# Delta rule on half-size blocks and array tiles, and instructions in a new order, in an eight-core kernel

## The chip, the cores and the metric

The kernel runs on the 8 cores of one Trainium2 chip, two dies of four cores. Each core takes 8 of the 64 sequences, 16 tokens each, so 128 rows, and computes the whole network for them; the cores exchange nothing. The metric is the device time in microseconds of the slowest core. All data and products are float32.

## The reference, cut to what matters

The network is a tokenizer and four layers, each an attention-like block and a mixture of experts, with a residual and a layer norm around each. The change touches the tokenizer's end, the first layer, the gated linear attention of the second (a1), the delta rule of the fourth (a3) and the experts of the fourth (f3). What a3 computes (cut; 8 heads, head size 64):

```python
k = _ln(_mlp(x, Mk_W2, Mk_W1, False), normk_g, normk_b)
v = _mlp(x, Mv_W2, Mv_W1, False)
q = _ln(x @ Wq.T, normq_g, normq_b)
eta = softplus(_mlp(x, Meta_W2, Meta_W1, False)) * 0.1
alpha = sigmoid(_mlp(x, Malpha_W2, Malpha_W1, False))
v_hat = _mlp(v, Mvh_W2, Mvh_W1, True)
def step(mem, inp):                  # once for each of the 16 tokens
    y_t = einsum('bhvk,bhk->bhv', mem, q_t)
    kn = k_t / maximum(norm(k_t), 1e-12)
    err = einsum('bhvk,bhk->bhv', mem, kn) - vh_t
    decay = a4 * eye - e4 * (kn[:, :, :, None] * kn[:, :, None, :])
    mem = einsum('bhvk,bhkl->bhvl', mem, decay) - e4 * (err[:, :, :, None] * kn[:, :, None, :])
    return (mem, y_t)
return out @ out_W.T + out_b
```

Before it, in order: the tokenizer is a masked product of 5000 inputs with a weight of 16 x 5000 x 128, 41 MB a core, followed by a two-way attention (a0); f0 is 8 experts of 128 x 512 and 512 x 128, of which two have a gate, and each result passes a layer norm of its own; a1 has three branches (linear attention with a forget gate, attention over 32 slots, attention over 64 knowledge rows) mixed by a softmax of three; f3 is 16 routed and 2 shared experts.

## The kernel before, in words

Each engine has one program, written by hand in order; there is no planner. Engines wait for each other by semaphores. `o.tell(ins, name)` counts a result on its semaphore, `done(name, n)` is waited for, `o.step` and `tell_step` also make the engine itself wait until the instruction has ended, and `begin` and `end` split such a wait, so that something else can run between. The table `LINES` lists, for each semaphore that is shared, the results in the order in which they are told. Every matmul goes through the helper `mm` (L181).

**Tokenizer.** The weights come in 4 groups of 13 pieces of 3 chunks (the last piece as 3 single chunks), through 8 slots in the tensor `big`, by SyncE's queue (L228). VectorE multiplies each piece by its mask (L265); TensorE multiplies it on four column tiles of 32 columns. While group g streams, group g - 1 goes through a0, one step after each piece: `a0_hidden_pe` and `a0_hidden_dve` (i is the piece's number in the group). `a0_natb_pe` puts a bias in three banks, `a0_pick_pe` picks sums, and `a0_ratio_dve` (L578, L579) divides them. For the third group the pick stands at i = 9, the ratio at i = 10 and the biases for the last group at i = 11. `keep_warm(n, to)` is n products of the identity with itself whose result nobody reads. Group 3 goes through `a0_pe` and `a0_dve` with nothing to stream beside it.

**f0.** `up_pe` and `down_pe` are the two products of an expert (L181), three ups ahead. VectorE sums the result (L901), takes moments (L902, L903), ScalarE makes 1/sqrt, POOL subtracts the mean and multiplies gamma (L922, L923), and `weigh` (L886, L890) multiplies by the gate and adds to the residual `hN`, two experts later. Buffers `zb`, `zt`, `zst` have 2, 3 and 3 places.

**a1.** About 60 small instructions on 128 columns. The longest path is forget gate, scan, hat, sl, num, normalisation `wn`, its transpose `wT`, `wln`, product `wo`.

**a3.** The 16 steps are done at once: a matrix for each head and sequence, 16 by 16, strictly lower triangular, is kept in 128 by 128 block-diagonal matrices (8 sequences of 16 rows), and (I + N)^-1 is applied by doubling: squaring N gives powers, and each power is applied. The 8 heads are handled as two halves x = 0 and 1, four heads b each. `full[x]` holds the decay factors spread over blocks (`spread`, L1883), `mt[x]` is N, the tensor `nu3[x]` holds N transposed (128 columns) and the vectors u (64 columns) for each head. `by_heads` makes k by k and k by q products, `turn` and `turn_back` transpose, `square` multiplies N by (N | u), `power_act` copies the power, `state` adds to u (L1912), `query` makes the query matrix `pt[x]`, `fourth` applies the fourth power and the eighth, and a last group of products gives y. Four matmuls stand in each of turn, turn_back, square and fourth. ScalarE copies 512 columns at a time, VectorE multiplies and adds 512.

**f3.** As f0, on 18 experts with 7 weight slots, three ups ahead; the load of expert x waits until `down` of expert x - 7 is done.

Of the kernel before, what the change touches and what calls it, by code (L numbers as in the profile page):

```python
# [34 lines left out]
def pack_columns():  # L35
# [18 lines left out]
    l3 = [("a3_cw", 128, 4), ("a3_cb", 128, 1), ("a3_kvea2", 128, 256), ("a3_wq", 128, 512), ("a3_k1", 64, 512),  # L54
# [93 lines left out]
def build(nc, a, out):  # L148

    ctx = ExitStack()  # L150
    with ctx:
# [130 lines left out]
        def tok_pe(pe, o):  # L282
            pe.wait_ge(*done("tokx_spread"))
            for u, (g, c0, n) in enumerate(pieces):
# [18 lines left out]
                if u >= 12 and u - first_piece[g] < (8 if g == GROUPS - 1 else CHUNKS * GC):  # L303
                    keep_warm(2, bank(0 if u - first_piece[g] < 2 else tok_bank(g + 1), 0, 128))
# [536 lines left out]
        def f0_pe(pe, o):  # L841
# [3 lines left out]
            for x in range(3):  # L845
                up_pe(pe, o, x)
# [1389 lines left out]
```

## Time and profile before

| | us |
|---|---|
| runs, median (lowest to highest of 3) | 358.07 (356.87 to 359.44) |
| the profiled execution, its own time | 356.49 |
| its span, slowest core (core 0) | 354.6 |
| spans of all cores | 350.2 to 354.6 |
| TensorE busy | 303.9 (86%) |
| VectorE busy | 217.8 (61%) |
| ScalarE busy | 145.6 (41%) |
| POOL busy | 29.1 (8%) |
| DMA, bytes moved | 76.95 MB |
| of the chain that ended last: TensorE | 62% |
| of it: DMA | 16% |
| of it: VectorE | 13% |

The span runs from the first to the last instruction of a core; the time of a run also holds what lies around it. Stages of core 0, by the moments that start a layer norm: the tokenizer and a0 end at 162.5, f0 at 184.7, a1 at 198.6, the second layer's experts at 244.4 with the mamba block, its convolutions and experts at 279.9, a3 at 315.1, and f3 with the store fills the rest. "busy" counts overlapping records once. PEld is TensorE's loading of weights, beside PE.

### The profile page before, as it was taken

Reading aid. Unit: us, or ns where it says so; the run is one execution under the profiler, and the core shown is the slowest. Engines: PE = TensorE matmul, PEld = TensorE weight load, DVE = VectorE, ACT = ScalarE, POOL = GpSimd, SP = SyncE. Lnnn points to the kernel's source line nnn. Section 1 sums busy time; section 2 is a strip of 40 time slices with the busy share of each in tenths; the row PEclk is TensorE's granted clock in tenths of the full one; section 3 lists DMA queues with packets and bytes.
Section 4 is the critical chain, followed back from the end, with each engine's and each line's share of the span. In section 5 each row is a group of like instructions: output and inputs, shape, how many; then the busy total and the mean of one; then the engine's idle time right before and its main releaser. Section 6 shows DMA issues by size and latency. Waiting matters only on the chain.

```text
span 354.6 us, 7655 instructions; the slowest of 8 cores (350.2 to 354.6 us)
## 1 busy us (share of the span) xinstructions
PE 303.9 (86%) x3105; PEld 246.1 (69%) x3105; DVE 217.8 (61%) x465; ACT 145.6 (41%) x416; POOL 29.1 (8%) x57
## 2 busy tenths in 40 slices
PE   0335679996999998999998899998999998999996
PEld 0223457574747755748986798478989867989896
DVE  0355688877977896435486674894687764335122
ACT  2000003411331261153846426853679275338562
POOL 2000000000000000003450032270000000000000
PEclk9999978999589999689999999999999999999999
DMA  7999999999999999992560069950036700003970
GB/s 197 331 342 339 333 345 341 337 297 338 348 340 332 328 338 317 331 355 97 156 218 1 2 177 309 342 224 0 2 118 211 266 1 0 2 0 108 289 256 10
DMA packets 16165, 76.95 MB, mean 217 GB/s; under 512 B 1793, under 2 KB 2433, under 8 KB 15490
## 3 DMA queue, kind: packets, MB, share of 16 engines
q1 hardware_dynamic: 16130, 76.47, 65.6%
q8 instruction: 24, 0.39, 0.5%
q14 instruction: 11, 0.09, 0.1%
HBM read 76.39 MB, written 0.07 MB: 216 GB/s over the span
## 4 chain that ended last, share of the span: by engine, by line
PE 62%; DMA 16%; DVE 13%; ACT 4%; issue 3%; SPq 1%; POOL 0%; DVEq 0%; ACTq 0%
PE banks L181 60%; DMA big<-tok_w 15%; DVE big L265 3%; DMA wslot<-ffn 2%; DVE big L1439 1%; SPq L228 1%; DVE stat L313 1%; ACT big L537 1%; PE banks L350 0%; DVE xN L328 0%; DVE big L1421 0%; DVE zst L902 0%; DVE xT L333 0%; DVE zb L901 0%; ACT hid L800 0%
## 5 line engine op out<-in xcount | busy, mean ns | idle before, releaser
L265 DVE TENSOR_TENSOR big<-big,weights 128x1536 f32<-128x1536 f32 (+1 forms) x54 | 90.5, 1697 | 36.4 <-DMA big<-tok_w 35.6
L181 PE MATMUL banks<-weights 128*128 128x128 f32 (+5 forms) x616 | 90.5, 357 | 0.5 <-ACT weights L537 0.4
L181 PE MATMUL banks<-big,side 128*32 128x128 f32 x1248 | 55.6, 323 | 37.0 <-DVE big L265 37.0
L181 PEld LDWEIGHTS banks<-weights 128*128 128x128 f32 (+2 forms) x616 | 65.5, 187 | 25.2 <-issue 23.7
L181 PEld LDWEIGHTS banks<-big,side 128*32 128x32 f32 x1248 | 37.8, 127 | 49.5 <-DVE big L265 31.9
L309 ACT ACTIVATE stat<-stat,eps 128x1 f32<-128x1 f32 x11 | 3.2, 295 | 87.6 <-DVE stat L314 87.6
L181 PE MATMUL banks<-wslot,hid 128*128 128x128 f32 x280 | 36.8, 276 | 0.8 <-DVE zN L832 0.5
L181 PEld LDWEIGHTS banks<-wslot,hid 128*128 128x128 f32 x280 | 33.8, 192 | 1.3 <-ACT big L804 0.6
L181 PE MATMUL banks<-xT,wslot 128*128 128x128 f32 x240 | 31.4, 278 | 0.8 <-DMA wslot<-ffn 0.4
L181 PEld LDWEIGHTS banks<-xT,wslot 128*128 128x128 f32 x240 | 28.7, 192 | 1.7 <-issue 1.1
L181 PE MATMUL banks<-big 128*128 128x128 f32 (+4 forms) x150 | 25.9, 327 | 1.8 <-DVE big L1889 0.7
L181 PEld LDWEIGHTS banks<-big 128*128 128x128 f32 (+2 forms) x150 | 19.8, 184 | 7.4 <-issue 4.5
L832 DVE SCALAR_TENSOR_TENSOR hN<-banks,gate,hN 128x128 f32<-128x128 f32 x27 | 9.5, 351 | 23.6 <-PE banks L181 23.0
L537 ACT ACTIVATE weights<-banks 128x1024 f32<-128x1024 f32 x14 | 13.9, 1023 | 22.0 <-PE banks L181 22.0
L800 ACT ACTIVATE hid<-banks,weights 128x128 f32<-128x128 f32 x72 | 20.0, 374 | 7.0 <-PE banks L181 7.0
L916 POOL TENSOR_TENSOR big<-weights,xN 128x1024 f32<-128x1024 f32 x1 | 2.4, 2350 | 161.1 <-DVE xN L328 161.1
L181 PE MATMUL banks<-big,weights 128*128 128x128 f32 (+5 forms) x104 | 13.4, 298 | 0.5 <-ACT big L537 0.2
L181 PEld LDWEIGHTS banks<-big,weights 128*128 128x128 f32 (+5 forms) x104 | 10.7, 165 | 3.3 <-issue 1.8
L800 ACT ACTIVATE big<-banks,weights 128x128 f32<-128x128 f32 x40 | 11.3, 364 | 3.2 <-PE banks L181 3.2
L823 DVE SCALAR_TENSOR_TENSOR hid<-banks,nb,big 128x128 f32<-128x128 f32 x40 | 11.3, 344 | 1.3 <-ACT big L804 1.0
L181 PE MATMUL banks<-weights,big 128*128 128x128 f32 (+5 forms) x40 | 9.3, 349 | 1.5 <-DVE big L1122 1.1
L181 PE MATMUL banks<-xpad,weights 128*128 128x128 f32 x82 | 9.9, 275 | 0.5 <-ACT xpad L1534 0.5
(379 smaller groups left out, 359.6 us busy)
## 6 DMA issues: line engine op xcount, KB each, us to landing
big<-tok_w SPq DMA_DIRECT2D x51, 768.0 KB, 15.2
wslot<-ffn SPq DMA_DIRECT2D x31, 512.0 KB, 5.8
wslot<-ffn SPq DMA_DIRECT2D x8, 384.0 KB, 4.3
side<-ffn SPq DMA_DIRECT2D x5, 512.0 KB, 4.6
weights<-pack SPq DMA_DIRECT2D x1, 2387.5 KB, 16.1
weights<-pack SPq DMA_DIRECT2D x1, 2387.0 KB, 18.5
weights<-pack SPq DMA_DIRECT2D x1, 2310.5 KB, 21.3
weights<-tok_m SPq DMA_DIRECT2D x1, 1728.0 KB, 14.8
```

The source lines that it names most:

```text
L181: return nc.tensor.matmul(o, l, r, start=start, stop=stop, skip_group_check=True, **kw)
L228: sp.dma_start(dst, src).then_inc(S[name], 16)
L265: o.tell(V.tensor_tensor(w, w, m.unsqueeze(2).to_broadcast([128, n, ET, D]), ALU.mult), "tok_masked")
L309: o.step(A.activation(dst, var, ACT.Ln, bias=eps[:, 0:1]))
L313: o.step(V.bn_stats(st, src))
L537: o.tell(A.activation(ex_of(g, cc), PS[:, b0 * 512:(b0 + 2) * 512], ACT.Exp), "a0_exp")
L800: last = A.activation(dst[:, f * 128:(f + 1) * 128], up(x, f), func, bias=W(name, 4 * e + f, 4 * e + f + 1), scale=-1.0 if k == 2 else 1.0)
L823: last = V.scalar_tensor_tensor(out=hid_slot(x)[:, at], in0=up(x, f), scalar=nb2[:, 4 * e + f:4 * e + f + 1], in1=exp_slot(x)[:, at], op0= ...
L832: o.tell_step(V.scalar_tensor_tensor(out=sink, in0=result(x), scalar=g[:, e:e + 1], in1=sink, op0=ALU.mult, op1=ALU.add), "ffn_sum")
L916: o.tell(Q.tensor_tensor(xb[:, :, :], W("f0_b2").rearrange("p (e d) -> p e d", d=D), xN[:, :].unsqueeze(1).to_broadcast([128, 8, D]), ALU. ...
L1439: o.tell(V.tensor_tensor_scan(quarter(dA[c], q), quarter(dA[c], q), bank(4 + q), 0.0, ALU.mult, ALU.add), "a2_scan")
```

## The change

In a3 the block-diagonal matrices are kept as two blocks of 64 by 64, one in rows 0 to 63 and one in rows 64 to 127, side by side in 64 columns: `full`, `mt`, `pt`, `mw` have 256 columns instead of 512, and `nu3` 128 for each head instead of 256. Products run on the array tiles (0, 0) and (64, 64), written to the two halves of one bank's partitions; `by_heads` uses all four 64 by 64 tiles; y uses tiles (64h, 64x) and writes the two h to different banks. Transposes on the tiles are products with the identity. s is computed by two products of 128 columns instead of four of 64, k by two halves of 256 columns on row tile 64, and v's first product moves behind g. The order of all engines in a3 and a1 is new, x = 1 now goes before x = 0. In the tokenizer the ratio of the third group moves to `a0_dve`, biases move, and keep_warm grows. f0 gives POOL the gate and has one more buffer of each kind; f0 and f3 run two ups ahead.

```diff
@@ token stage @@
-                    keep_warm(2, bank(0 if u - first_piece[g] < 2 else tok_bank(g + 1), 0, 128))
+                    keep_warm(3 if u - first_piece[g] < 4 else 2, bank(0 if u - first_piece[g] < 2 else tok_bank(g + 1), 0, 128))
+        def a0_kvb_pe(pe, g):
+            if g:
+                pe.wait_ge(*done("a0_ratio", g))
             mm(bank(7, 0, 128), ones1[:, :], natb[:, 128:256], True, False)
...
             elif i == 9 and g == GROUPS - 2:
                 a0_pick_pe(pe, o, g)
-            elif i == 11 and g == GROUPS - 2:
-                pe.wait_ge(*done("a0_ratio", g + 1))
                 a0_natb_pe(pe)
                 mm(bank(4, 0, 384), ones1[:, :], natb[:, 256:640], True, False)
...
-            elif i == (10 if g == GROUPS - 2 else 11):
+            elif i == 11 and g < GROUPS - 2:
                 a0_ratio_dve(dve, o, g)
...
             a0_xc_dve(dve, o, g)
+            a0_ratio_dve(dve, o, g - 1)
@@ f0 (f3 likewise: first + 2, x + 2) @@
-            for x in range(3):
+            for x in range(2):
                 up_pe(pe, o, x)
             for x in range(8):
-                if x + 3 < 8:
-                    up_pe(pe, o, x + 3)
+                if x + 2 < 8:
+                    up_pe(pe, o, x + 2)
...
-                o.step(Q.tensor_scalar(zt[:, x % 3], zb[:, x % 2], zst[:, x % 3, 6:7], None, ALU.subtract))
+                pool.wait_ge(*done("gates", 1))
+                o.step(Q.tensor_scalar(zt[:, x % 4], zb[:, x % 3], zst[:, x % 4, 6:7], gate[:, x:x + 1], ALU.subtract, ALU.mult))
...
-                if x >= 2:
-                    added = o.begin(weigh(x - 2, added))
+                if 2 <= x <= 5:
+                    added = weigh(x - 2, added)
...
+                if x == 5:
+                    added = weigh(4, added)
+            for x in range(5, 8):
+                added = weigh(x, added)
@@ a1, VectorE @@
             dve.wait_ge(*done("a1_en"))
+            o.step(V.tensor_tensor(hat[:, 128:256], qk[:, 128:256], en, ALU.mult))
...
+            dve.wait_ge(*done("a1_vcopy"))
             o.step(V.tensor_reduce(sm1[:, 0:4], x3_, AX_X, ALU.max))
...
+            n = o.begin(V.tensor_tensor(sIn, sIn, gS, ALU.mult))
             dve.wait_ge(*done("a1_rstd"))
             o.tell(V.tensor_scalar(wn, wn, sm1[:, 26:27], sm1[:, 28:29], ALU.subtract, ALU.mult), "a1_wn")
+            o.end(n)
+            o.tell(V.tensor_tensor(sIn, sIn, xT[:, :], ALU.add), "a1_sin")
@@ a3 @@
+        def halves(to, left, right, n=64):
+
+            for b in range(4):
+                for h in range(2):
+                    r = slice(64 * h, 64 * h + 64)
+                    last = mm(PS[r, to * 512 + b * n:to * 512 + (b + 1) * n], left[r, b], right[r, b], tile_position=(64 * h, 64 * h))
+            return last
...
+            o.tell(mm(bank(0, 0, 128), W("a3_vkae2", 0, 128), x3), "a3_svk")
+            o.tell(mm(bank(1, 0, 128), W("a3_vkae2", 128, 256), x3), "a3_sae")
+            pe.wait_ge(*done("a3_silu"))
+            for h in range(2):
+                o.tell(mm(bank((3, 5)[h], 0, 256), sk, W("a3_vk1", h * 256, (h + 1) * 256)[64:128], tile_position=(64, 0)), "a3_k")
...
+            by_heads((5, 6), kT, "a3_g")
+            mm(bank(4), sv, W("a3_vk1")[0:64], True, False)
+            pe.wait_ge(*done("a3_hsilu"))
+            o.tell(mm(bank(4), sh3, W("a3_h1"), False, True), "a3_v")
...
+                        last = mm(PS[r, to * 512 + b * 64:to * 512 + (b + 1) * 64], left[r, b], W("ident")[r, r], tile_position=(64 * h, 64 * h))
...
+                o.tell(halves(2 * x, h4(mw[x] if lv else mt[x]), nu3[x], 128), f"a3_lv{x}")
...
+                o.tell(halves(5 + x, nu3[x][:, :, 0:64], h4(right[x])), f"a3_p4{x}")
...
+            turn(1)
             pe.wait_ge(*done("a3_qraw"))
...
             turn(0)
+            square(1, 0)
             square(0, 0)
+            turn_back(1)
             pe.wait_ge(*done("a3_qT"))
+            by_heads((4, 7), qT, "a3_gq")
             turn_back(0)
+            square(1, 1)
             square(0, 1)
```

## Rows read from the trace of the kernel before

**Rows 1.** Spans and mean granted TensorE clock of two cores.
```profile
core 0: 354.6 us, clock 0.961
...
core 2: 353.2 us, clock 0.981
```

**Rows 2.** Windows: length, PE PEld DVE ACT POOL busy (instructions), clock, DMA share, GB/s.
```profile
84.00:88.00 4.00, 2.66 (x37) 2.08 (x36) 2.26 (x2) 0.54 (x3) 0.00 (x0) 1.00 0.98 339
...
140.00:144.00 4.00, 2.33 (x42) 1.56 (x32) 3.62 (x5) 0.00 (x0) 0.00 (x0) 0.98 1.00 309
144.00:148.00 4.00, 3.94 (x33) 2.71 (x32) 0.83 (x3) 0.82 (x3) 0.00 (x0) 0.50 1.04 333
```

**Rows 3.** Timeline, core 0, token end: start, us, engine, line, instruction, [idle before <- releaser].
```profile
139.47 0.36 DVE L578 RECIPROCAL rec<-banks 128x32 f32<-128x32 f32 x1 [2.19 <-PE banks L181]
...
140.09 3.56 DVE L265 TENSOR_TENSOR big<-big,weights 128x1536 f32<-128x1536 f32 x4
...
141.90 0.86 PE L181 MATMUL banks<-big,side 128*32 128x128 f32 x24 [1.67 <-DVE big L265]
...
146.09 0.30 DVE L313 BATCH_NORM_STATS2 stat<-banks 128x6 f32<-128x128 f32 x1 [2.44 <-PE banks L181]
...
162.47 0.30 DVE L313 BATCH_NORM_STATS2 stat<-banks 128x6 f32<-128x128 f32 x1 [0.65 <-PE banks L181]
```

**Rows 4.** Timeline of core 2, the same two moments.
```profile
147.60 0.30 DVE L313 BATCH_NORM_STATS2 stat<-banks 128x6 f32<-128x128 f32 x1 [1.48 <-PE banks L181]
...
161.23 0.30 DVE L313 BATCH_NORM_STATS2 stat<-banks 128x6 f32<-128x128 f32 x1 [0.65 <-PE banks L181]
```

**Rows 5.** The loads of the token weights, core 0: issues and time to landing.
```profile
L228 SPq DMA_DIRECT2D big<-tok_w x54: 327/328/1539, 2.1 to 132.9; - x54
...
DMA to landing us min/median/max: 7.3/15.1/25.4
```

**Rows 6.** Timeline of a3, core 0.
```profile
282.43 1.07 DVE L1847 SCALAR_TENSOR_TENSOR big<-banks,weights,big 128x120 f32<-128x120 f32 x3
...
291.42 1.71 PE L181 MATMUL banks<-big 64*128 64x128 f32 x16
...
293.02 0.69 DVE L1893 TENSOR_TENSOR big<-big,banks 128x512 f32<-128x512 f32 x1
...
295.79 0.42 DVE L1889 TENSOR_TENSOR big<-banks,la 128x256 f32<-128x256 f32 x1 [1.29 <-PE banks L181]
...
296.36 1.54 PE L181 MATMUL banks<-big 128*128 128x192 f32 x8 [0.71 <-DVE big L1889]
...
299.85 2.77 PE L181 MATMUL banks<-big 128*128 128x192 f32 x16
...
302.98 10.22 PE L181 MATMUL banks<-big 64*128 64x128 f32 x80
...
313.23 0.60 ACT L1836 ACTIVATE big<-banks 128x512 f32<-128x512 f32 x1 [3.18 <-PE banks L181]
...
315.08 0.30 DVE L313 BATCH_NORM_STATS2 stat<-banks 128x6 f32<-128x128 f32 x1 [3.09 <-PE banks L181]
```

**Rows 7.** Timeline, core 0: two token pieces on four column tiles.
```profile
137.33 1.52 PE L181 MATMUL banks<-big,side 128*32 128x128 f32 x48
```

**Rows 8.** Line L181 by operands: length of a record in ns, min/median/max.
```profile
L181 PE MATMUL banks<-wslot,hid x280: 275/275/377, 168.9 to 351.8; 128*128 128x128 f32 x140
```

**Rows 9.** Timeline of f0's end, core 0.
```profile
181.99 0.28 DVE L901 TENSOR_TENSOR zb<-banks,big 128x128 f32<-128x128 f32 x1
```

**Rows 10.** Timeline of a1's end, core 0.
```profile
197.61 0.49 PE L181 MATMUL banks<-weights,big 128*128 128x128 f32 x2
```

**Rows 11.** Timeline of TensorE in f3, core 0.
```profile
331.99 1.13 PE L181 MATMUL banks<-xT,wslot 128*128 128x128 f32 x8 [0.42 <-DMA wslot<-ffn]
...
347.41 1.13 PE L181 MATMUL banks<-xT,wslot 128*128 128x128 f32 x8 [0.28 <-ACT hid L800]
...
349.27 2.84 PE L181 MATMUL banks<-wslot,hid 128*128 128x128 f32 x24
```

More of the change, by code:

```diff
@@ L481, in a0_pe @@
             a0_xt_pe(pe, o, g)
-            keep_warm(1, bank(0, 0, 128))
+            a0_kvb_pe(pe, g)
             a0_proj_pe(pe, o, g)
@@ L1002, in a1_pe @@
             o.tell(mm(bank(3, 0, 128), hat[:, 128:256], hat[:, 0:128]), "a1_sl")
-            keep_warm(2, bank(0, 384, 512))
-            pe.wait_ge(*done("a1_c1"))
-            o.tell(mm(bank(7, 256, 259), c1[:, 0:128], W("a1_c2w")), "a1_sc")
+            o.tell(mm(bank(2, 0, 128), W("a1_sgw"), xT[:, :]), "a1_gs")
+            keep_warm(1, bank(0, 384, 512))
             pe.wait_ge(*done("a1_slm"))
@@ L1115, in a1_dve @@
-            o.step(V.tensor_scalar(wn, bank(3, 128, 256), sm1[:, 16:17], None, ALU.mult))
-            moments(o, wn, sm1[:, 20:26], sm1[:, 26:28], "a1_var")
+            n = o.begin(V.reciprocal(sm1[:, 16:17], sm1[:, 15:16]))
+            dve.wait_ge(*done("a1_sc"))
+            c_add = o.begin(V.tensor_tensor(pC, bank(7, 256, 259), W("a1_c2b"), ALU.add))
+            o.end(n)
+            n = o.begin(V.tensor_scalar(wn, bank(3, 128, 256), sm1[:, 16:17], None, ALU.mult))
+            o.end(c_add)
@@ L1118, in a1_dve @@
+            c_max = o.begin(V.tensor_reduce(sm1[:, 12:13], pC, AX_X, ALU.max))
+            o.end(n)
+            n = o.begin(V.bn_stats(sm1[:, 20:26], wn))
+            o.end(c_max)
+            o.tell(V.tensor_scalar(sm1[:, 13:14], sm1[:, 12:13], -1.0, None, ALU.mult), "a1_cshift")
+            o.end(n)
+            o.tell(V.bn_aggr(sm1[:, 26:28], sm1[:, 20:26]), "a1_var")
             dve.wait_ge(*done("a1_ret"))
+            n = o.begin(V.tensor_tensor(sIn, bank(5, 0, 128), xT[:, :], ALU.subtract))
@@ L1119, in a1_dve @@
+            o.end(p_rec)
+            o.tell(V.tensor_tensor(e3, e3, bc4(sm1[:, 4:8]), ALU.mult), "a1_pe")
+            o.end(n)
             dve.wait_ge(*done("a1_gsig"))
-            o.step(V.tensor_tensor(sIn, bank(5, 0, 128), xT[:, :], ALU.subtract))
-            o.step(V.tensor_tensor(sIn, sIn, gS, ALU.mult))
-            o.tell(V.tensor_tensor(sIn, sIn, xT[:, :], ALU.add), "a1_sin")
+            n = o.begin(V.tensor_tensor(sIn, sIn, gS, ALU.mult))
             dve.wait_ge(*done("a1_rstd"))
@@ L1764, in a3_pe @@
                 for b in range(4):
-                    last = mm(PS[x * 64:x * 64 + 64, 4 * 512 + b * 128:4 * 512 + (b + 1) * 128], nu3[x][:, b, 128:192], tile(pt[x], b))
+                    for h in range(2):
+                        r = slice(64 * h, 64 * h + 64)
+                        at = (2 * h + 1) * 512 + b * 64
+                        last = mm(PS[64 * x:64 * x + 64, at:at + 64], nu3[x][r, b, 64:128], h4(pt[x])[r, b], tile_position=(64 * h, 64 * x))
                 o.tell(last, "a3_y")
@@ L1785, in a3_act @@
             o.tell(A.activation(la3[:, 2:4, :], la3[:, 2:4, :], ACT.Ln, bias=one[:, 0:1]), "a3_l")
-            act.wait_ge(*done("a3_vT"))
-            o.tell(A.activation(vT3, h4(bank(1)), ACT.Copy), "a3_vTcopy")
             act.wait_ge(*done("a3_kk"))
@@ L1797, in a3_act @@
-            o.step(A.activation(sh3, bank(0, 0, 128, rows=64), ACT.Exp, scale=-1.0))
-            o.step(A.activation(sh3, sh3, ACT.Ln, bias=one[0:64, 0:1]))
-            o.tell(A.activation(sh3, sh3, ACT.Exp, scale=-1.0), "a3_hsig")
+            act.wait_ge(*done("a3_n2"))
+            n1 = o.begin(A.activation(st3[:, 26:34], st3[:, 18:26], ACT.Ln, scale=2.0 ** 20))
+            o.end(h1)
+            h2 = o.begin(A.activation(sh3, sh3, ACT.Ln, bias=one[0:64, 0:1]))
+            o.end(h2)
+            o.tell(A.activation(sh3, sh3, ACT.Exp, scale=-1.0), "a3_hsig")
@@ L1810, in a3_act, with back_act @@
+            def back_act(x):
+                act.wait_ge(*done(f"a3_tr{x}", 2))
+                o.tell(A.activation(mw[x], bank(5 + x, 0, 256), ACT.Copy), f"a3_mw{x}")
+            turned_act(1)
             turned_act(0)
@@ L1888, in first_u @@
                 v = bank(4).rearrange("p (b x d) -> p x b d", x=2, d=64)[:, x_]
-                o.tell(V.tensor_tensor(nu3[x_][:, :, 128:192], v, m.unsqueeze(2).to_broadcast([128, 4, 64]), ALU.mult), f"a3_u{x_}")
-            o.step(spread(0))
-            dve.wait_ge(*done("a3_g", 1))
-            o.tell(V.tensor_tensor(mt[0], full[0], bank(5), ALU.mult), "a3_m")
+                o.tell(V.tensor_tensor(nu3[x_][:, :, 64:128], v, m.unsqueeze(2).to_broadcast([128, 4, 64]), ALU.mult), f"a3_u{x_}")
@@ L1894, in a3_dve @@
+            sp1 = o.begin(spread(1))
             dve.wait_ge(*done("a3_hsig"))
             o.tell(V.tensor_tensor(sh3, sh3, bank(0, 0, 128, rows=64), ALU.mult), "a3_hsilu")
-            o.step(spread(1))
-            dve.wait_ge(*done("a3_g", 2))
+            o.end(sp1)
+            dve.wait_ge(*done("a3_g"))
+            o.tell(V.tensor_tensor(mt[1], full[1], bank(6, 0, 256), ALU.mult), "a3_m1")
+            dve.wait_ge(*done("a3_mvq"))
+            dve.wait_ge(*done("a3_sdq"))
+            o.tell(V.scalar_tensor_tensor(out=st3[:, 62:63], in0=st(0)[0], scalar=-1.0, in1=st(0)[1], op0=ALU.mult, op1=ALU.mult),
+                   "a3_qshift")
```

387 lines of the change are left out of this document (186 added, 201 removed), and 29 rows, old and new, of tables (LINES, l3).

## The prediction

> **What bounds the kernel now.** I read the spans of the cores first, then busy time by windows, the timeline of each changed stage, and the chain of waits.
>
> Core 0 is the slowest with 354.6 us at a mean granted clock of 0.961 (core 4 is like it), core 2 has 353.2 at 0.981 [rows 1]. From 84 to 88 us TensorE was busy 2.66 of 4 us, as it waited for masks; from 140 to 144 it was busy 2.33 of 4, and from 144 the clock stood at 0.50, the lower level (1.2 GHz) [rows 2]. On core 0 the stage behind it, from the moments at 146.09 to those at 162.47, takes 16.4 us [rows 3]; core 2, at the higher clock there, takes 147.60 to 161.23 = 13.6 [rows 4]. So the low clock costs 2.8 us, on the cores that set the time.
>
> The DMA engines stand at a share of 0.98 to 1.04 while the token weights stream [rows 2]; the last are issued at 132.9 and the shortest landing is 7.3 us, so they are there by about 140.2 [rows 5]. The last masks are late for another reason: VectorE had reached a0_ratio (L578) and stood 2.19 us for TensorE's pick, with four masks queued behind it; TensorE then stood 1.67 us for the first of them [rows 3].
>
> The delta rule stage (a3) runs from the end of the conv, 282.43 + 1.07 = 283.50, to its moments at 315.08: 31.6 us [rows 6]. I call 283.5 zero. Its first half is a chain through all engines; its last third is TensorE, 80 records in 10.22 us. A record is half of one float32 matmul. On 128 columns they come 0.112 apart, (2.84 - 0.275)/23 by the 24 records of [rows 11] and the length of one in [rows 8]; on 192 columns 0.163, (2.77 - 0.33)/15 [rows 6].
>
> **Tiles.** In the token rows four column tiles share the array: 48 records in 1.52 us are 12 rounds of four, (1.52 - 0.27)/11 = 0.114 us a round [rows 7]. Four tiles cost what one full record costs. Two row tiles of 64 rows overlapped too: 16 records of g took 1.71 us [rows 6], where one after the other needs 15 x 0.112 + 0.275 = 1.95. No row has a 64 by 64 tile on 64 columns. Bounds for a pair of them: 0.056, half the 128-column pitch, and 0.112, no gain from fewer columns. I take 0.058, as the pitch follows the columns from 192 to 128.
>
> What moves to such tiles: before, 16 transposes of one record (at 0.112, 1.8 us), 32 records of squaring at 0.163 (5.2), 48 of fourth() (5.4), 16 of y (1.8), 32 of g and gq (3.6): 17.8 us. After, 320 records, 160 pairs: turns 64 (two records for each 64 by 64 product with the identity, where one transposed 128 by 128), squaring 64, fourth 96, y 32, g and gq 64. Squaring keeps 128 columns (32 pairs at 0.112, 3.6), 128 pairs at 0.058 are 7.4: 11.0 us, 6.8 less.
>
> VectorE on half the columns: 0.69 to 0.42 us [rows 6]. ScalarE's copy of 512 columns takes 0.60 [rows 6]; for 256, between 0.30 and 0.60, I take 0.39 by VectorE's ratio. A burst of 8 rounds on 64 columns, from release to reader, is 0.10 (a first record, 377 against 275 ns, [rows 8]) + 7 x 0.058 + 0.22 (a last record, shorter than 0.275 by the columns) + 0.04 = 0.77; squaring 1.2.
>
> The chain in the new order, in us from zero, before (trace) and after (worked):
> - s: four products of 64 weight columns become two of 128, and silu is done on 128 columns first. bn_stats takes k in two halves, the first while the second is made, and the v product on 512 columns stands behind g now, not ahead of the transposes of k. g starts 7.92 before, 6.1 after.
> - first product with g: 9.5 to 8.3. VectorE's chain bounds (n2, fac, fb, dec, spread, hsilu).
> - first squaring: 12.9 to 10.75, behind v (two records of 512 columns, 1.1) and both turns.
> - ScalarE does four qT activations (1.5, an estimate from 0.60 for 512 columns in one) ahead of the first powers, now 12.9 and 13.35; then turn back, gq, and the second squarings from 14.85 to 16.65.
> - three fourth() a half, each 0.77, with 0.42 of VectorE or 0.39 of ScalarE between, the halves alternating: last y starts at 21.35. yT 22.2 (before 313.23, that is 29.7), output product 1.2, moments 24.0 (31.6).
>
> That is 7.6 less; I count 7.0, as some hops of 0.04 are left out. With pairs at 0.112, four turns, g, gq, y and three fourth() on the path get 0.4 to 0.5 each: it saves 3.
>
> **The other parts.**
> - Token end: a0_ratio goes behind the last masks, a0_natb from i = 11 to i = 9. From the pick's end, about 139.4 (L578 starts at 139.47), TensorE runs through: natb 1.4, two pieces at 0.86, three single chunks at 0.4, end at about 142.9 to 143.9 instead of 146.1; the weights (140.2) are no bound. Three groups get four more keep_warm, 12 x 0.22 us, mostly where TensorE waits as at 84 us; 0.5 of it may land at the end. Gain 2.0. Ratio behind xc (0.55) hides under gathr, xt and xtd on ScalarE; the third natb product waits on it ahead of the projection, which waits for xtd anyway. Without its 1.67 us of standing still, core 0 should keep the higher clock; then core 2 sets the time (353.2, not 354.6), less the same 2.0, rounded down together to 3.0.
> - f0: the last sum starts at 181.99 [rows 9], well after its product ended, behind an add that needs POOL. Gate products leave VectorE (POOL takes the gate as second operand of the same instruction) and the adds go behind the last sum. But POOL, two instructions an expert, is then back to back: gain 0.4 (0 to 1.0). Ups two ahead instead of three change no total on TensorE.
> - a1: hat no longer stands behind two reductions of x (0.3 each, as 128 columns of moments), rstd goes ahead of cexp, wn ahead of the last sIn product. wo, at 197.61 [rows 10], moves to about 196.4. The sIn chain starts earlier as psT goes ahead of peT, and takes no time of its own. Gain 1.2 (0.5 to 1.8).
> - f3: with two ups ahead an expert's weights are wanted one down (0.89) later and a slot is freed one down sooner. Two stalls go, 0.42 for the DMA and 0.28 before 347.41 [rows 11], where the profile names ScalarE, long done, and the last load is just landing. Gain 0.7.
> - The packed weights (a3_vk1, a3_ea1, same4) change shape, not their arrival: pack4 is there long before a3, nothing.
>
> Sum: 7.0 + 3.0 + 0.4 + 1.2 + 0.7 = 12.3. The profiled execution took 356.49 (span 354.6 plus 1.9) and would go to 344.2; the median of the runs, 358.07, lies 1.6 above it: 358.07 - 12.3 = 345.8, so 346.
>
> **Rivals.**
> - A, tiles take turns. The two 64 by 64 tiles write different partitions of one bank. If they alternate, 256 records at 0.058 and 64 at 0.112 are 22 us where 17.8 stood: a3 loses 4.2 on TensorE against 3 to 4 that the order gives, net 0, total 5.3, 353. Against it: four column tiles ran together into one bank [rows 7]. For it: the overlapping row tiles [rows 6] wrote two banks. Chance 0.08. The Trainium skill (TensorEngine Tiling (Array Packing), Gotcha 1: PSUM Pressure) states it as a rule: different row tiles cannot access the same PSUM bank simultaneously. By that rule the time is this rival's, 353.
> - B, no gain from 64 columns: a pair at 0.112, because 64 columns of weights bound it. The total is 8.3: 350. No row excludes it. Chance 0.11.
> - C, the clock falls within a3, as TensorE now waits for VectorE (0.75 ahead of v's second half, 0.5 ahead of the second turn). The low stretch on core 0 cost 2.8 [rows 3, 4]; here 3 to 5, 350. Against it: ahead of that fall TensorE had stood still 1.67 of 4 us [rows 2]; the worked chain has no such stretch. Chance 0.07.
> - D, slower: a 64 by 64 tile cannot take its next weights while it multiplies, so that a pair takes twice 0.107. 160 pairs are then 34 us against 17.8: +16.4, less 5.3 and 3 to 4: +8, 366. It decides from 0.16 us a pair ((17.8 + 8.3)/160). For it: first records take 0.10 longer [rows 8]. Against it: the rounds of 0.114 [rows 7]. Chance 0.04.
>
> **How the numbers follow.** Forecast 0.70, A 0.08, B 0.11, C 0.07, D 0.04. The forecast's own range is 342 to 349.5 (a3 5 to 9, token 1 to 4.5, the small ones 1 to 3.5). 342 to 354 takes in A, B and C and leaves out D and the tails. About 1% is what a measurement can tell from no change: up to 354.5 is faster. Faster 0.91 (forecast, B, C, most of A), within 1% 0.05, slower 0.04.
>
> **What would show it.** Right: 16 records of fourth() in about 0.7 us; conv to moments 24 to 26; a0_ratio of the third group behind the last mask; wo 1.2 us earlier against xT; no stall on the DMA in f3. Wrong: a pair of 64 by 64 records 0.1 us apart or more; a granted clock of 0.5 within a3; the last token product still after 145.

## The result, and the profile after

Before: 357.47 us (median of 4 runs), after: 344.33 us (of 4). Ratio 0.960, 95% interval 0.950 to 0.969; in a second comparison 343.18 us against 357.7, ratio 0.957 (0.949 to 0.965). Forecast: 346, range 342 to 354. In some executions two or more cores of a die ran at a clock of about 0.9 and took some 15 us longer; the ratios and the times below leave such executions out, and the spans such dies (so the first "after" is 343.35). The profiled execution took 345.31 us (before 356.49), the span of its slowest core 343.5 (354.6).

Spans and mean granted clock of the cores, after:

```profile
core 0: 336.1 us, clock 0.985
core 1: 343.5 us, clock 0.985
core 2: 342.1 us, clock 0.985
core 3: 340.0 us, clock 0.985
...
core 7: 336.7 us, clock 0.949
die 0 (median of its cores): 341.0 us, clock 0.985
```

Before, a low clock behind the token stage made cores 0 and 4 the slowest [rows 1]. Now cores of one mean clock, 0.985, end 7.4 us apart: core 0 at 336.1, core 1 at 343.5. I split the span at the moments (the bn_stats rows) and compare the slowest core of each kernel. The last column is core 3 of an experiment told below (pack2_early), for which I had the same split. Where one up product fewer stands ahead of the first down product, the first moments of f0 come 0.9 earlier and the rest of f0 is that much longer, so the rows of f0 are to be read together.

| Stretch, us | before, core 0 | after, core 1 | pack2_early, core 3 |
|---|---|---|---|
| start to token moments | 146.1 | 141.9 | 141.9 |
| to the moments ahead of f0 (a0) | 16.4 | 13.6 | 13.6 |
| to the first moments in f0 | 7.9 | **14.6** | 7.0 |
| rest of f0 | 14.3 | 14.8 | 14.8 |
| a1 | 14.0 | 12.3 | 12.3 |
| f1, a2, f2 | 81.3 | 81.2 | 81.2 |
| a3 with the conv | 35.2 | 26.8 | 26.8 |
| f3 | 39.5 | 38.3 | 38.3 |
| span | 354.6 | 343.5 | 335.9 |

**a3.** Timeline, core 1, after: start, us, engine, line, instruction, [idle before <- releaser].

```profile
280.99 1.07 DVE L1879 SCALAR_TENSOR_TENSOR big<-banks,weights,big 128x120 f32<-128x120 f32 x3
...
288.47 0.69 PE L182 MATMUL banks<-big 64*64 64x64 f32 x32
...
289.86 0.40 DVE L1930 TENSOR_TENSOR big<-big,banks 128x256 f32<-128x256 f32 x1
...
292.23 0.68 PE L182 MATMUL banks<-weights,big 64*64 64x64 f32 x16
...
292.75 1.92 PE L182 MATMUL banks<-big 64*64 64x128 f32 x32
...
293.24 1.51 ACT L1855 ACTIVATE big<-banks,weights 128x128 f32<-128x128 f32 x4
...
295.81 0.38 ACT L1849 ACTIVATE big<-banks 128x256 f32<-128x256 f32 x1 [0.51 <-PE banks L182]
296.31 0.42 DVE L1944 TENSOR_TENSOR big<-big,banks 128x256 f32<-128x256 f32 x1 [0.50 <-PE banks L182]
296.53 6.81 PE L182 MATMUL banks<-big 64*64 64x128 f32 x160
```

The conv ends at 280.99 + 1.07 = 282.06, my zero; the moments stand at 305.23, 23.2 later, against 31.6 [rows 6]. The turn at 292.23 is 16 records, eight pairs of 64 by 64 tiles, in 0.68 us: (0.68 - 0.05 - 0.22)/7 = 0.058 a pair. The 32 records of g on four tiles took 0.69. The last burst holds 160 records in 6.81 us where 80 took 10.22 [rows 6]. ScalarE copies 256 columns in 0.38, VectorE takes 0.42 for them.

**The token stage and what followed it.** The same timeline, the entry to f0:

```profile
139.34 2.48 PE L182 MATMUL banks<-big,side 128*32 128x128 f32 x72
...
141.89 0.30 DVE L314 BATCH_NORM_STATS2 stat<-banks 128x6 f32<-128x128 f32 x1 [0.55 <-PE banks L182]
...
142.83 0.36 DVE L580 RECIPROCAL rec<-banks 128x32 f32<-128x32 f32 x1
...
155.54 0.30 DVE L314 BATCH_NORM_STATS2 stat<-banks 128x6 f32<-128x128 f32 x1 [0.65 <-PE banks L182]
...
158.78 3.36 PE L182 MATMUL banks<-weights 128*128 128x32 f32 x14 [3.35 <-DMA weights<-pack]
...
161.94 0.42 PE L351 MATMUL banks<-weights,xN 128*128 128x128 f32 x1
162.46 0.29 DVE L334 COPY xT<-banks 128x128 f32<-128x128 f32 x1 [5.33 <-PE banks L351]
...
163.32 5.47 PE L182 MATMUL banks<-xT,wslot 128*128 128x128 f32 x24
...
168.58 1.11 PE L182 MATMUL banks<-wslot,hid 128*128 128x128 f32 x8
...
170.16 0.29 DVE L903 BATCH_NORM_STATS2 zst<-zb 128x6 f32<-128x128 f32 x1
```

The ratio (L580) stands behind the last masks, and TensorE takes the last token products without the wait of 1.67 us [rows 3]. But TensorE's program has `a1_prep_pe`, 6 records for a1 with packed weights of their own (pack2), and the 8 filler records of `ln_pe` ahead of the transpose that f0 needs. Those weights are the last load that is issued ahead of the end of the token stage. Before, they were there when the moments came (on core 0 they landed at 157.0, the moments stood at 162.47); now the moments come first (155.54 on core 1, the weights land at 158.7). TensorE stands 3.35 us at this place, its clock falls, and f0 begins at the low level. Windows of core 1 (length, then PE, PEld, DVE, ACT and POOL busy with instructions, granted clock, DMA share, GB/s):

```profile
152.00:156.00 4.00, 3.24 (x32) 2.20 (x24) 1.78 (x7) 1.00 (x4) 0.00 (x0) 1.00 1.04 342
156.00:160.00 4.00, 1.22 (x6) 1.22 (x6) 0.46 (x2) 0.78 (x3) 2.60 (x3) 0.81 1.06 360
160.00:164.00 4.00, 3.46 (x17) 3.08 (x16) 0.68 (x4) 0.00 (x0) 0.80 (x5) 0.50 0.66 248
164.00:168.00 4.00, 4.00 (x21) 4.00 (x21) 2.08 (x12) 2.12 (x9) 0.00 (x0) 0.50 0.02 10
```

On core 0 of the same execution, whose clock stayed high, the same instructions show what it costs:

```profile
155.80 1.83 PE L182 MATMUL banks<-weights 128*128 128x32 f32 x14 [1.49 <-DMA weights<-pack]
...
158.50 2.92 PE L182 MATMUL banks<-xT,wslot 128*128 128x128 f32 x24
...
161.26 1.06 PE L182 MATMUL banks<-wslot,hid 128*128 128x128 f32 x8
```

There the 14 records take 1.83 us instead of 3.36 and the 24 records 2.92 instead of 5.47. From the moments ahead of f0 to the first in f0 core 0 needs 8.4 us, core 1 14.6; the eight cores spread from 8.3 to 14.6. The low clock costs more than the wait: core 2 stood only 1.76 us for these weights, little more than core 0 with 1.49, but ran at 0.50 from 160 to 164 us and needed 13.1.

**f3.** TensorE, core 1, after: the bursts are 0.89 apart but for the small products of the gate, and no row from 308 us to the end names a wait for the DMA, where two stalls stood before, of which one names it [rows 11]:

```profile
324.78 1.06 PE L182 MATMUL banks<-xT,wslot 128*128 128x128 f32 x8
325.67 1.06 PE L182 MATMUL banks<-wslot,hid 128*128 128x128 f32 x8
...
338.18 2.84 PE L182 MATMUL banks<-wslot,hid 128*128 128x128 f32 x24
```

### The profile page after: what moved, and what is told of

Its sections match the earlier page's. It is cut to its first block, busy times and chain, and to the rows that moved or that the text cites. A ratio compares the mean times of both kernels' runs of the same rounds, so it can differ in the third digit from the quotient of the medians.

```text
span 343.5 us, 8026 instructions; the slowest of 8 cores (336.1 to 343.5 us)
## 1 busy us (share of the span) xinstructions
PE 293.2 (85%) x3293; PEld 239.5 (70%) x3293; DVE 213.1 (62%) x458; ACT 143.9 (42%) x417; POOL 30.1 (9%) x57
## 4 chain that ended last, share of the span: by engine, by line
PE 54%; DMA 25%; DVE 12%; SPq 3%; ACT 3%; issue 2%; POOL 1%; DVEq 0%; ACTq 0%; POOLq 0%
PE banks L182 53%; DMA big<-tok_w 19%; DMA weights<-pack 6%; DVE big L266 4%; SPq L229 3%; DVE big L1452 1%; PE banks L351 0%; POOL zt L927 0%; DVE big L1434 0%; ACT big L1855 0%; DVE stat L314 0%; DVE xT L334 0%; ACT hid L796 0%; ACT big L803 0%; DVE weights L568 0%
## 5 line engine op out<-in xcount | busy, mean ns | idle before, releaser
L182 PE MATMUL banks<-weights 128*128 128x128 f32 (+4 forms) x632 | 88.3, 344 | 3.7 <-DMA weights<-pack 3.4
L182 PE MATMUL banks<-big,side 128*32 128x128 f32 x1248 | 53.6, 316 | 35.4 <-DVE big L266 35.1
L182 PEld LDWEIGHTS banks<-weights 128*128 128x128 f32 (+2 forms) x632 | 64.5, 180 | 26.5 <-issue 20.7
L182 PEld LDWEIGHTS banks<-big,side 128*32 128x32 f32 x1248 | 36.8, 125 | 47.4 <-DVE big L266 29.6
L182 PE MATMUL banks<-xT,wslot 128*128 128x128 f32 x240 | 34.0, 291 | 0.1
L182 PEld LDWEIGHTS banks<-xT,wslot 128*128 128x128 f32 x240 | 31.4, 206 | 0.5 <-DVE hid L821 0.3
L803 ACT ACTIVATE hid<-banks,weights 128x128 f32<-128x128 f32 x72 | 20.4, 372 | 8.1 <-PE banks L182 8.1
L182 PE MATMUL banks<-big 64*64 64x64 f32 (+4 forms) x278 | 18.5, 256 | 1.1 <-DVE big L1446 0.4
L182 PEld LDWEIGHTS banks<-big 64*64 64x64 f32 (+2 forms) x278 | 12.8, 138 | 5.6 <-issue 2.6
L796 ACT ACTIVATE hid<-banks,weights 128x128 f32<-128x128 f32 x32 | 9.2, 371 | 11.1 <-PE banks L182 11.1
L182 PE MATMUL banks<-weights,big 64*64 64x64 f32 (+6 forms) x104 | 11.1, 267 | 0.8 <-ACT big L1845 0.4
## 6 DMA issues: line engine op xcount, KB each, us to landing
weights<-pack SPq DMA_DIRECT2D x1, 2387.5 KB, 15.3
```

The source lines that it names most:

```text
L182: return nc.tensor.matmul(o, l, r, start=start, stop=stop, skip_group_check=True, **kw)
L796: last = A.activation(hid_slot(x)[:, f * 128:(f + 1) * 128], up(x, f), ACT.Relu, bias=W("f0_b1", 4 * e + f, 4 * e + f + 1))
L803: last = A.activation(dst[:, f * 128:(f + 1) * 128], up(x, f), func, bias=W(name, 4 * e + f, 4 * e + f + 1), scale=-1.0 if k == 2 else 1.0)
```

## The experiments

Each ran beside the kernel before on its chip: experiments 1, 2, 4 and the first call of 3 on one, 5 to 7 on a second, 8 to 10 and the second call of 3 on a third. "From f0's first moments to the end" is the last part of a core's span; it was 183.3 to 184.7 us on the eight cores before and 173.3 or 173.4 on all eight after.

**1. The changed kernel again.**

> The changed kernel, unchanged, beside the kernel before on this chip, as the measure for the three that follow. Theory P (the packed weights for a1 are late): TensorE's program has a1's preparation ahead of the transpose that f0 needs, the preparation waits for those weights until 156 to 159 us, and TensorE then runs at the low clock. Rival R (something else in f0, its own expert weights or the DMA engines' load, sets the first f0 product). Both expect here 0.96 of the kernel before, with 5 to 8 us from the moments of the stage before f0 to the first product above what the cores with an early landing show.

Measured: 343.18 us, ratio 0.957 (0.949 to 0.965). The stretch ahead of f0's first moments was 7.0 to 13.0 us, 13.0 on the slowest core (341.3), 7.0 on cores 0 and 3, whose moments came late (156.9 and 157.5) and found the weights there. Over both profiles of the changed kernel 14 cores stood for these weights, and on 10 of them the clock was at the low level behind the wait; they had stood 1.37 to 3.35 us, the other four 1.47 to 1.58.

**2. a1's preparation behind two up products.**

```diff
         def _(pe):
...
-            a1_prep_pe(pe, o)
             ln_pe(pe, o, 1, 4)
...
             for x in range(2):
                 up_pe(pe, o, x)
+            a1_prep_pe(pe, o)
             for x in range(8):
```

> a1's preparation on TensorE (14 records, 1.6 us at the high clock) stands behind the first two expert products instead of ahead of the transpose. Theory P: the wait for the packed weights is gone, the clock stays high, the first f0 product of core 1 comes at about 163 instead of 168.6, core 0's (which waited only 1.5 us) 0.8 later than before since the 1.6 us now lie on its path; total 4 to 6 us less than the changed kernel, 0.945 to 0.95 of the kernel before. Rival R: the first product stays where it is or the expert weights are named as what TensorE waits for; total within 1 us of the changed kernel. Rival L (given back later): the first product comes 5 us earlier, but f0's later expert weights are then late, and the total gains under 2 us.

Measured: 341.42 and 339.88 us, the changed kernel beside it 342.2 to 343.3. The stretch is 7.7 us on all eight cores, 0.7 more than on a core without a wait. My 14 records were wrong: the preparation is 6, the other 8 are filler. TensorE, core 3, the 6 in the third row:

```profile
156.51 0.33 PE L351 MATMUL banks<-weights,xN 128*128 128x128 f32 x1 [0.86 <-DVE xN L329]
...
157.60 2.03 PE L182 MATMUL banks<-xT,wslot 128*128 128x128 f32 x16
159.47 0.78 PE L182 MATMUL banks<-weights 128*128 128x32 f32 x6
160.09 1.11 PE L182 MATMUL banks<-xT,wslot 128*128 128x128 f32 x8
161.03 1.06 PE L182 MATMUL banks<-wslot,hid 128*128 128x128 f32 x8
```

**3. The packed weights three experts earlier**, run twice.

```diff
-            for x in range(WSLOTS - 1):
+            for x in range(3):
                 expert_load(sp, x)
             load(sp, WP[2][:, :], a["pack2"], "pack2")
+            for x in range(3, WSLOTS - 1):
+                expert_load(sp, x)
```

> The packed weights of a1 are loaded behind three experts instead of six; TensorE's order is that of the changed kernel. An expert takes about 1.4 us of DMA here, so they should land near 154.5 instead of 158.7 on core 1. Theory P: no wait, the clock stays high, the preparation hides ahead of the transpose again; core 1's first product at about 161.5, total 5 to 7 us less than the changed kernel, 0.94 to 0.945 of the kernel before. Rival R: within 1 us of the changed kernel. Rival L: the first product comes 5 to 7 us earlier, the fourth to sixth expert, landing about 1.5 us later than before, stop TensorE instead, and the total gains under 2 us.

> pack2_early once more, with more rounds. The theory of the late packed weights wants from the moments behind a0 to the first f0 moments 7.0 us on all cores and a total of 0.950 of the kernel before; the rival (the gain is given back later) wants 0.957 to 0.96, as the changed kernel measured.

Measured: the stretch is 7.0 us on all 16 cores of the two profiles, and all ran f0 at the high clock. Core 3:

```profile
154.93 2.05 PE L182 MATMUL banks<-weights 128*128 128x128 f32 x16
157.18 0.33 PE L353 MATMUL banks<-weights,xN 128*128 128x128 f32 x1 [0.20 <-DVE xN L331]
...
158.27 2.92 PE L182 MATMUL banks<-xT,wslot 128*128 128x128 f32 x24
161.03 1.06 PE L182 MATMUL banks<-wslot,hid 128*128 128x128 f32 x8
```

No wait on a pack, and no load late behind it: 173.3 or 173.4 us to the end on 14 of the 16 cores, and 174.8 and 174.9 on two whose clock fell at the start of a3. Theory P holds on every core: both ways of taking the wait away end it, and none of the 24 cores has the low clock there. Rival R (something else in f0) falls, and so does rival L (given back later). The size of the total I had overrated. The five runs have a median of 340.34 us, the six of the changed kernel 343.2; the second call gave 0.954 of the kernel before (0.943 to 0.965). That is some 3 us, not 5 to 7; the two intervals overlap, so the total alone decides nothing here, and the stretch does. The medians of the dies went from 338.3 and 339.2 (experiment 1) to 336.5 and 335.3 (the first call), but the slowest of eight is now a core whose token stage ended late. Core 0 of the first profile:

```profile
112.00:116.00 4.00, 2.14 (x53) 1.55 (x45) 2.53 (x5) 0.38 (x2) 0.00 (x0) 1.00 1.00 349
116.00:120.00 4.00, 3.43 (x37) 2.69 (x34) 3.68 (x3) 0.44 (x2) 0.00 (x0) 0.56 1.03 339
120.00:124.00 4.00, 4.00 (x37) 3.35 (x35) 1.56 (x1) 0.54 (x3) 0.00 (x0) 0.50 0.97 332
...
136.00:140.00 4.00, 4.00 (x61) 2.13 (x58) 4.00 (x3) 1.03 (x1) 0.00 (x0) 1.00 0.73 180
```

TensorE was busy 2.14 of 4 us as it waited for masks at the start of a group (VectorE itself had stood 1.61 us for token weights), the clock fell to the low level, TensorE then fell behind, and at 136 us it is the DMA that waits (share 0.73). This core's token moments stand at 146.3, those of the other seven at 140.1 to 143.2. This is how the late cores come about in all eleven profiles that have the ratio behind the masks and at most three filler products: on 8 of 88 cores the token moments stand behind 145.5 us, and each of the 8 was at the low clock for 10 to 21 us between 113 and 134; of the other 80 cores one was.

**4. Filler as before the change (two small products for a chunk, not three).**

```diff
-                    keep_warm(3 if u - first_piece[g] < 4 else 2, bank(0 if u - first_piece[g] < 2 else tok_bank(g + 1), 0, 128))
+                    keep_warm(2, bank(0 if u - first_piece[g] < 2 else tok_bank(g + 1), 0, 128))
```

> The token stage keeps TensorE busy with two small products for a chunk everywhere, as the kernel before had it, instead of three in the first chunks of a group; all else as changed. Theory W: the third product only fills waits, and the clock behind the token stage stayed high because TensorE no longer stands 1.67 us for the masks; then nothing changes, within 0.7 us of the changed kernel, and the 13.6 us from the token moments to the next stay on all cores. Rival W2: it is the third product that holds the clock; then some cores show 16.4 us there again, and the slowest core is up to 2.8 us later (less where the wait for the packed weights hides it).

Measured: 342.72 us in one run, spans of 335.9 to 340.9; token moments 141.7 (median core), against 141.1 and 141.5 with three. Two of eight cores took 15.3 and 16.8 us in a0, with three products none and one of eight in the two profiles of the changed kernel. But over the eight profiles with three products, of this and the other experiments on the changed kernel, it was 13 of 64 cores. So neither theory holds as written: the clock behind the token stage does not stay high on all cores, with two products or with three. What the third one is worth this cannot measure.

**5. The token stage's change alone, and the same without the third filler.** Both are the kernel before with (cut: the key product, `a0_kvb_pe`, moves too, and one filler product in `a0_pe` goes):

```diff
-            elif i == 11 and g == GROUPS - 2:
-                pe.wait_ge(*done("a0_ratio", g + 1))
                 a0_natb_pe(pe)
...
-            elif i == (10 if g == GROUPS - 2 else 11):
+            elif i == 11 and g < GROUPS - 2:
                 a0_ratio_dve(dve, o, g)
...
+            a0_ratio_dve(dve, o, g - 1)
```

> The kernel before with the token stage's part of the change alone (a0_ratio behind the last masks, natb and the key products moved, three small products for a chunk at the start of a group). Theory P: the last token moments come 4 us earlier (141 to 142 instead of 145 to 147) on most cores, but TensorE then waits for the packed weights of a1; from the next moments to the first f0 moments 9 to 14 us instead of 7.9, and the slowest core gains 0 to 2 us: 0.995 to 1.0 of the kernel before. Rival (the gain of the token stage arrives, as the prediction counted it): 3 to 4 us less, 0.99.

> As token_only, without the third small product. If the moved a0_ratio alone does it: token moments as in token_only within 0.5 us on the median core. If the third product does part of it: about 1 us later, and more cores with 16 us instead of 13.6 from these moments to the next.

Measured: token_only 355.09 and 357.51 us, ratio_only 356.78 and 358.63, the kernel before beside them 355.6 to 359.8 (median 357.4): no gain that can be measured. Token_only's token moments have a median of 142.1 instead of 145.8, but cores 5 and 6, the earliest (140.8 and 140.9), had their a0 done at 154.5 and then took 14.2 and 13.5 us to f0's first moments; core 2, the latest (147.2), took 7.9. Core 5:

```profile
156.42 3.36 PE L181 MATMUL banks<-weights 128*128 128x32 f32 x14 [2.05 <-DMA weights<-pack]
159.57 0.42 PE L350 MATMUL banks<-weights,xN 128*128 128x128 f32 x1
```

So the new wait needs nothing of a3, f0 or a1: a token stage that ends sooner runs into it by itself. In ratio_only the median is 144.8, in the right direction for a share of the filler; but experiment 6, with the changed token stage whole, had 144.1 in its profile. The spread of the stage from execution to execution is as large, and the share of the third product stays open.

**6. Products of one tile together.** The order within a burst in `halves` and `turn_halves`; `by_heads`, y and all else as changed:

```diff
-            for b in range(4):
-                for h in range(2):
+            for h in range(2):
+                for b in range(4):
```

> The changed kernel with the products on 64 by 64 tiles in another order: all four of one tile, then all four of the other, instead of one of each in turn. If two tiles overlap only when their products alternate in the queue (a tile takes its own products one behind the other, and the queue is read in order), a burst of 16 records on 64 columns goes from 0.64 us to 15 x 0.058 + 0.22 = 1.1, the last burst from 6.8 to 10 or more, and the delta rule stage is 4 to 6 us longer. If the order does not matter (the records are short on their own account, 0.029 apart, with no pair at once): no difference, within 0.7 us of the changed kernel.

Measured: 346.68 us, 0.969 (0.963 to 0.976). a3 is 2.1 us longer on all eight cores (20.7 instead of 18.6 from its last inner moments); the rest of the difference of 3.5 us to the changed kernel lies in the token stage, whose moments came as late as 150.0 in the profile. The 16 records of one turn on core 6, first and last start, of h_outer and then of the changed kernel:

```profile
L182 PE MATMUL banks<-weights,big x16: 218/218/268, 292.9 to 293.7; 64*64 64x64 f32 x16
```

```profile
L182 PE MATMUL banks<-weights,big x16: 218/218/267, 288.7 to 289.1; 64*64 64x64 f32 x16
```

Starts spread over 0.75 us (292.93 to 293.68) instead of 0.46. Neither expectation fits whole: order matters, but the second tile did not wait for the first to be done. Its records begin at 293.22, 0.29 behind the first, and then run beside them. Here the two tiles overlap fully when their products alternate in the queue, and partly when they do not.

**7. a3 alone**, the kernel before with the changed stage (`halves`, `turn_halves` and what calls them, and the shapes of its three packed weights).

```diff
+        def halves(to, left, right, n=64):
...
+                    last = mm(PS[r, to * 512 + b * n:to * 512 + (b + 1) * n], left[r, b], right[r, b], tile_position=(64 * h, 64 * h))
...
+                o.tell(halves(2 * x, h4(mw[x] if lv else mt[x]), nu3[x], 128), f"a3_lv{x}")
```

> The kernel before with the delta rule stage of the changed kernel alone (its functions and the shapes of its packed weights). If the stage's gain is its own: from the end of the conv to the moments 23.2 us instead of 31.6, nothing else moves, and from the first f0 moments to the end a core takes 184 - 8.5 = 175.5 us instead of 184; total 8 to 8.5 us less, 0.976 of the kernel before. Rival (the stage's weights or f3's first loads are late once it is short): TensorE waits for the DMA in f3, and the gain is 1 to 3 us smaller.

Measured: 348.9 us, ratio 0.975 (0.968 to 0.982), about 9 us. From the end of the conv, 280.67 + 1.08 = 281.75, to the moments at 304.91 are 23.2 us:

```profile
280.67 1.08 DVE L1866 SCALAR_TENSOR_TENSOR big<-banks,weights,big 128x120 f32<-128x120 f32 x3
...
304.91 0.30 DVE L313 BATCH_NORM_STATS2 stat<-banks 128x6 f32<-128x128 f32 x1 [2.71 <-PE banks L181]
```

From f0's first moments to the end: 175.0 or 175.1 us on four cores, 175.6 to 176.9 on the other four. The rival's waits for the DMA in f3 are there too, on some cores only (core 6 stands 0.44 and 0.57 us for expert weights), as they were before.

**8. a1 in its old order**, on top of pack2_early. VectorE as an example:

```diff
-            dve.wait_ge(*done("a1_en"))
-            o.step(V.tensor_tensor(hat[:, 128:256], qk[:, 128:256], en, ALU.mult))
...
             o.step(V.tensor_reduce(sm1[:, 0:4], x3_, AX_X, ALU.max))
...
+            o.tell(V.tensor_tensor(hat[:, 128:256], qk[:, 128:256], en, ALU.mult), "a1_hat")
```

> pack2_early with a1 (the mLSTM stage) in the order of the kernel before. If the stage's gain is its new order: from its entry to its moments 1.6 us longer than in the changed kernel, split as 9.2 and 4.8 us ahead of and behind its inner moments instead of 8.4 and 3.9 us, nothing else moved, total 1.6 us more than pack2_early. Rival (the gain came from f0's new tail or an earlier product of POOL): under 0.5 us longer.

Measured: 342.48 us in one run. On all eight cores 9.2 and 4.8 us ahead of and behind the inner moments instead of 8.4 and 3.9, so a1's order is worth 1.7; a further 0.4 went into the next stage (16.8 instead of 16.4). That is 2.1 from f0's first moments to the end (175.5 against 173.3).

**9. Three ups ahead in f3**, on top of pack2_early.

```diff
-            for x in range(first, first + 2):
+            for x in range(first, first + 3):
...
-                if x + 2 < FIRST[4]:
-                    up_pe(pe, o, x + 2)
+                if x + 3 < FIRST[4]:
+                    up_pe(pe, o, x + 3)
```

> pack2_early with three up products ahead in f3 instead of two, as before. If the slot's earlier release and the later want of the weights saved f3's stalls: TensorE waits again for DMA once or twice, f3 is 0.7 to 1.2 us longer (up to 1.9 on a core where the load lands late). Rival (the stalls went because a3 is shorter, or for another reason): no wait, within 0.2 us of pack2_early from the first f0 moments to the end.

No time of it can be set beside the others, so I read the stretches of cores 4 to 7, which are those of pack2_early up to f3. From f0's first moments to the end: 174.5, 173.8, 177.1 and 175.6 us against 173.3. The waits are back; core 4, then core 6:

```profile
314.57 1.13 PE L182 MATMUL banks<-xT,wslot 128*128 128x128 f32 x8 [0.57 <-DMA wslot<-ffn]
328.08 1.13 PE L182 MATMUL banks<-xT,wslot 128*128 128x128 f32 x8 [0.16 <-DMA wslot<-ffn]
```

```profile
318.50 1.23 PE L182 MATMUL banks<-xT,wslot 128*128 128x128 f32 x8 [1.67 <-DMA wslot<-ffn]
```

So with the shorter a3 two ups ahead are worth 0.5 to 3.8 us by core (on core 6 the clock fell behind the wait of 1.67 us, which is part of the 3.8), and the stalls did not go because a3 is shorter. From the kernel before to the changed one f3 went from 38.6 to 39.9 us by core to 38.3.

**10. More filler**, on top of pack2_early. It changes the result: the fillers behind the last chunks overwrite the first 128 columns of what `a0_hidden_pe` has put into bank 4 for the last group (its natb row). Only its time is read.

```diff
-                if u >= 12 and u - first_piece[g] < (8 if g == GROUPS - 1 else CHUNKS * GC):
-                    keep_warm(3 if u - first_piece[g] < 4 else 2, bank(0 if u - first_piece[g] < 2 else tok_bank(g + 1), 0, 128))
+                if u >= 12 and (g < GROUPS - 1 or u - first_piece[g] < 8 or u in (PIECES - 3, PIECES - 2)):
+                    keep_warm(5 if u - first_piece[g] < 4 else 2, bank(0 if u - first_piece[g] < 2 else tok_bank(g + 1), 0, 128))
```

> pack2_early with more filler for TensorE in the token stage: five small products for a piece instead of three in the first four pieces of a group, two behind two of the last single chunks. Theory F (the token stage ends late on single cores because TensorE stands still at the start of a group, its clock falls and it then falls behind the weights): no core has the low level between 112 and 144 us or behind it, all token moments lie within 141 to 143, no 15 to 17 us to the next moments, and the slowest core is 2 to 4 us earlier than in pack2_early; 0.94 of the kernel before. Rival (filler only takes time, the fall comes anyway): token moments 1 to 3 us later on all cores and the low level still on one core in five; 0.955 or more.

Measured: 340.88 us in one run. None of its eight cores took more than 13.7 us in a0, and their token moments lie close together (142.5 to 144.9), but the median, 142.9, is about 1 us later than in pack2_early. Both theories got half: the spread shrinks, the floor rises, and the slowest core (338.9) is where it was (338.1 and 340.3). In this profile no core has the low clock from 58 us to the end; in the two of pack2_early 9 of 16 cores have it between 58 and 150 us. Over all spans of the two kernels on this chip, 28 cores each, those with more filler lie between 336.4 and 339.0 us (median 337.3), those without between 333.0 and 339.9 (336.4). That filler holds the clock in the token stage is well supported by this, but the clock itself was seen in one profile only.

## Why the prediction came out as it did

The time lies in the range, 1.7 us below the forecast (2.7 by the median of 343.35). But the token step missed twice, in opposite directions, and that the sum came out so near is in part luck: between the two profiled executions 11.1 us were gained of 12.3, the token step 3.7 less than forecast, a3 1.4, a1 0.5 and f3 0.5 more.

- **a3** (7.0; measured 8.4, alone about 9 in time). The mechanism was right at each mark: g 6.4 behind zero (I had 6.1), first product with g 7.8 (8.3), first squaring 10.7 (10.75), the moments 23.2 (24.0). The pair at 0.058, drawn on from wider records, came out as taken. Two things made up the rest. I had counted 7.0 where my own chain gave 7.6, for hops left out that were not missing, and the last third ran 0.8 faster than written.
- **Rival A** (tiles take turns) did not occur. The tiles of one pair start 0.007 us apart (288.664 and 288.671 on core 6) and write different partitions of one bank. The rule of the Trainium skill (TensorEngine Tiling (Array Packing), Gotcha 1: PSUM Pressure) would by itself have made the turn 15 x 0.058 + 0.27 = 1.14 us; the trace has 0.68, and here the measurement decides. **B** and **D** fall by the same row.
- **Rival C** (clock falls in a3) did not set the time, but it exists: core 2 of after_again and cores 2 and 4 of pack2_early ran the start of a3 at the low level and took 1.4 to 1.6 us more. I had priced it at 3 to 5.
- **Token end, clock and f0's entry** (3.0) is the step that failed. Its parts were undersized: the token moments came 4.2 us earlier on the slowest core, not 2.0, and with the clock a0 ended 6.9 earlier; which part of the change gave more than I had counted no run separates. And the gain was taken to arrive. I costed the step at TensorE and VectorE and moved the moments ahead of f0 up without asking which load then comes last. Pack2, the packed weights of a1, lands at 156 to 159 us. It hid behind moments at 158 to 162; with moments at 154 to 156 it cost up to 7.6 us (14.6 against 7.0), the wait and the low clock behind it: 1.5 more on the 14 records, 2.5 more on the 24. Of 6.9 gained nothing was left on core 1. Experiments 2, 3 and 5 show it.
- "Core 0 should keep the higher clock" held in that execution, but not as a rule: over 11 profiles with the ratio behind the masks 18 of 88 cores needed over 15 us for a0, over the two with the old order 4 of 16. By these few the fall is no rarer than before; the wait of 1.67 us was not its cause, or not alone.
- **f0** (0.4): 22.2 us before, 7.0 + 14.8 = 21.8 without the wait; no run takes its parts singly, so that POOL's new work did it is not shown. **a1** (1.2): 1.7, and 1.7 in experiment 8. **f3** (0.7): 1.2. The stalls went as said, and experiment 9 brings them back; by the starts of the bursts the two of 0.42 and 0.28 had cost 1.0, since the bursts behind them came late by more than the idle time.
- The shortest landing of a load (7.3 us) says nothing on the last one. That the token weights were there at 140.2 on core 0 before is so by the trace, but my rows did not show it.

The sum, from core 0 before to core 1 after: 6.9 - 7.6 + 0.4 + 1.7 + 8.4 + 1.2 + 0.1 (f1 to f2) = 11.1, the difference of the spans. The medians differ by 14 to 15 us, since the profiled execution of the changed kernel was, by 2 us, its slowest, and that of the kernel before 1 us below its median.

## What to carry to other kernels

When a stage is made to end earlier, list the loads that landed in its shadow and what stands ahead of the next stage in each engine's program: work for a later stage that was free there becomes a wait, and on TensorE a wait of 3.35 us cost 7.6, as the clock fell behind it. On eight cores read the stretch on every core; a cure for the slowest one shows in the total only down to the next cause (here the spread of the token stage). Interleave the products of independent array tiles in the queue (here worth 2.1 us).

## What the hardware showed that I had not expected

- Pairs of 64 by 64 tiles ran together although both write one bank, at the pitch of one 64-column record (0.058); four tiles together took 0.69 us for 32 records.
- Grouped by tile the same 16 records spread over 0.75 us instead of 0.46: the second tile started 0.29 behind the first, so some of the overlap is found without interleaving.
- After TensorE had stood 3.35 us, the granted clock was 0.50 in both stretches from 160 to 168 us, in the second with TensorE busy 4.00 of 4.
- With nearly equal code of the token stage its moments lay between 140 and 150 us on 88 cores; all eight behind 145.5 followed a low clock of 10 to 21 us.
- A wait of 1.37 us was followed by the low clock on one core, waits of 1.47 to 1.58 us on four others were not.
